# Cross-attention and a quantised feed-forward layer: three 96-row products stacked as 128 + 128 + 32 rows, and x loaded transposed

## The diff under test

The three products over 96 rows (288 in all) become two over 128 rows and one over 32. Operands are stacked for it: `ctx_st` holds the leading part of all 96 channels with the rest of 32 in its first slot, the rest of 64 with the leading part of 64 in the second, and the leading part of the last 32 channels, in four copies, in the third; `at1`, `at2`, `at3` and `wp1`, `wp2`, `wp3` match. The host sends ctx in this form, three slots of 128 rows. The 32-row products of two G tiles and a V' tile read rows 0 to 31, 32 to 63 and 64 to 95 and stand next to each other in the program. x also comes transposed from the host; the mean is taken out of Wq's columns in the setup, and the deviation is the scale of the exponential, so the normalisation, the transposition and the split of x by batch go, and a split by group comes. The order of the work is changed on all engines, G has two PSUM banks, `x2n` and `down_ps` move to free columns of the scores' third bank, and `ht_ps` shares a bank.

```diff
+STACK_1 = [*range(CTX_DIM), *range(32)]
+STACK_2 = [*range(32, CTX_DIM), *range(64)]
+STACK_3 = [*range(64, CTX_DIM)] * 4
...
-        ht_ps, down_ps = free_ps[2], free_ps[2][:, 0:DIM]
-        y_ps, x2t_ps, xnt_ps = (score_ps[:, n, 0:TOKENS] for n in range(3))
+        ht_ps = free_ps[0][:, :].bitcast(BF16)[:, HIDDEN:2 * HIDDEN]
+        y_ps, x2t_ps, down_ps = (score_ps[:, n, 0:TOKENS] for n in range(3))
+        x2n = score_ps[:, 2, S_HEADS[2] * KEYS:S_HEADS[2] * KEYS + DIM]
+        G_BANK = (g_ps, free_ps[2])
...
+            def xt_rest(g, p):
+                pool.wait_ge(xt_hi_done, g + 1)
+                pool.tensor_tensor(xt_lo[:, p, :, :], xt_in[:, :, :], xt_hi[:, p, :, :].bitcast(F32),
+                                   ALU.subtract).then_inc(xt_split, 1)
...
-                        act.activation(part, part, ACT.Exp).then_inc(exp_done, 1)
+                        act.activation(part, part, ACT.Exp, scale=rstd1[:, p, k:k + 1]).then_inc(exp_done, 1)
...
+            def center_wq(half):
+                dve.tensor_reduce(out=wq_sum[:, hs], in_=wq_raw[:, hs, :], axis=AX.X, op=ALU.add)
+                dve.scalar_tensor_tensor(wq_raw[:, hs, :], wq_sum[:, hs].unsqueeze(2).broadcast_to([128, HC, DIM]),
+                                         -1.0 / DIM, wq_raw[:, hs, :], ALU.mult, ALU.add).then_inc(wq_centered, 1)
...
-                pe.matmul(out, at_hi[:, h, :], hi, start=True, stop=False)
-                pe.matmul(out, at_hi[:, h, :], lo, start=False, stop=False)
-                pe.matmul(out, at_lo[:, h, :], hi, start=False, stop=True).then_inc(g_ready, 1)
+            def g_main(bank_, p, h):
+                pe.matmul(out, at1[:, h, :], ctx_st[:, 0, cols], start=True, stop=False)
+                pe.matmul(out, at2[:, h, :], ctx_st[:, 1, cols], start=False, stop=False)
+            def g_rest(bank_, p, h):
+                rows = slice(h % 2 * 32, (h % 2 + 1) * 32)
+                pe.matmul(bank_[:, 0:GCOLS], at3[rows, h // 2, :], ctx_st[rows, 2, p * GCOLS:(p + 1) * GCOLS],
+                          start=False, stop=True).then_inc(g_ready, 1)
...
+                def make_next(m):
+                    two = (2 * m, 2 * m + 1) if next_group(i) else ()
+                    one = fills[m:m + 1]
+                    for n in two:
+                        next_g_main(n)
+                    for f in one:
+                        v_main(*f)
+                    for n in two:
+                        g_rest(G_BANK[n % 2], 1 - p, k * GH + n)
+                    for f in one:
+                        v_rest(*f)
...
+                        if runs(i - 5):
+                            pe.wait_ge(down_added, i - 4)
...
-                make_next_g(0)
-                transpose_h()
-                make_v(*fills[0]) if fills else None
+                make_next(0)
+                if i > 1:
+                    make_scores()
                 transpose_p(0)
                 transpose_p(1)
-                make_next_g(1)
+                make_next(1)
                 transpose_p(2)
                 project()
-                make_next_g(2)
                 transpose_x2()
-                transpose_next_x()
-                make_v(*fills[1]) if fills else None
                 make_down()
+                make_last_v()
+                make_up()
                 make_gate()
-                make_next_g(3)
-                make_up()
```

More of the change, by code:

```diff
@@ L60, in v_last, with load_at @@
     return max(c for c in range(V_CHUNKS) if V_CUTS[c] < (j + 1) * KEYS)
+def load_at(i, j):
+    return (v_last(j) + 1) * HC - 1 if any(f == (v_last(j) + 1) * HC - 1 for f, _ in fills_at(i)) and i < TURN else None
 def v_bank(n):
@@ L107, in sem @@
             return stack.enter_context(nc.semaphore(name))
[L109 to L112, removed]
+        at1 = sb("at1", [128, HEADS, DIM], F32R)
+        at2 = sb("at2", [128, HEADS, DIM], F32R)
+        wp1 = sb("wp1", [128, HEADS, DIM], F32R)
+        wp2 = sb("wp2", [128, HEADS, DIM], F32R)
+        low3 = sb("low3", [128, HEADS, DIM], F32R)
+        at3, wp3 = low3[0:64, 0:HEADS // 2, :], low3[64:96, :, :]
         bo = sb("bo", [128, DIM])
@@ L329, in step @@
                 k, p = j % GROUP, (j // GROUP) % 2
-                if runs(i) and i >= 1:
+                if k == 0 and next_group(i):
+                    sp.wait_ge(xt_split, g + 1)
+                    load_xt(g + 1)
+                if runs(i) and load_at(i, j) is None:
                     load_v(i, j, turn)
@@ L343, in step @@
                         store_v(f, tv)
-                    if i == 0 and f == HC - 1:
+                    if f == load_at(i, j):
                         load_v(i, j, turn)
@@ L391, in ctx_lo_part @@
                 cols = slice(p * GCOLS, (p + 1) * GCOLS)
+                if g == 0:
+                    pool.wait_ge(ident_ready, 2)
+                else:
+                    pool.wait_ge(xt_split, g)
                 pool.wait_ge(ctx_hi_done, g + 1)
-                pool.tensor_tensor(ctx_lo[:, cols], ctx_in[:, p, :], ctx_hi[:, cols].bitcast(F32), ALU.subtract)\
-                    .then_inc(ctx_split, 1)
+                for n, rows in ((0, slice(96, 128)), (1, slice(0, 64))):
+                    rest = ctx_st[rows, n, cols]
+                    pool.tensor_tensor(rest, ctx_in[rows, p, n, :], rest.bitcast(F32), ALU.subtract)\
+                        .then_inc(ctx_split, 1)
+                    pool.wait_ge(ctx_split, 2 * g + n + 1)
             ctx_lo_part(0, 0)
             norm_rstd(0, 0)
-            norm_center(0, 0)
-            norm_scale(0, 0)
+            xt_rest(0, 0)
             ctx_lo_part(1, 1)
@@ L473, in step @@
                         add_bias(1 - p)
+                split_next_g(0)
+                second_scales()
+                split_next_g(1)
+                split_next_g(2)
+                probabilities(0, 0, 12)
+                probabilities(1, 12, HEADS)
+                split_next_g(3)
+                hidden_scale()
             steps(step)
@@ L480, in ctx_hi_part, with xt_lead @@
                 act.wait_ge(ctx_loaded[p], loads * 16)
[L481 to L485, removed]
[L487 to L490 removed]
+                act.activation(ctx_st[:, :, p * GCOLS:(p + 1) * GCOLS], ctx_in[:, p, :, :], ACT.Copy)\
+                    .then_inc(ctx_hi_done, 1)
+            def xt_lead(g, p):
+                act.wait_ge(xt_loaded, (g + 1) * 16)
+                act.activation(xt_hi[:, p, :, :], xt_in[:, :, :], ACT.Copy).then_inc(xt_hi_done, 1)
+            def lead_at(c):
+                hs = slice(c * HC, (c + 1) * HC)
+                for n, at in enumerate((at1, at2)):
+                    act.wait_ge(a_ready, c // 2 * 4 + n * 2 + c % 2 + 1)
+                    act.activation(at[:, hs, :], A_BANK[c // 2 * 4 + n * 2 + c % 2].rearrange("p (h d) -> p h d", h=HC), ACT.Copy,
+                                   scale=SCALE).then_inc(at_hi_done, 1)
             def g_lead(bank_, n, p, h):
@@ L537, in lead_wp @@
                 def lead_wp(c):
-                    act.wait_ge(wp_ready, c + 1)
-                    act.activation(wp_hi[:, c * HC:(c + 1) * HC, :], SETUP[c][0:CTX_DIM, :]
-                                   .rearrange("p (h d) -> p h d", h=HC), ACT.Copy).then_inc(wp_hi_done, 1)
+                    hs = slice(c * HC, (c + 1) * HC)
+                    for n, wp in enumerate((wp1, wp2)):
+                        act.wait_ge(wp_ready, c // 2 * 4 + n * 2 + c % 2 + 1)
+                        act.activation(wp[:, hs, :], WP_BANK[n * 2 + c % 2].rearrange("p (h d) -> p h d", h=HC),
+                                       ACT.Copy).then_inc(wp_hi_done, 1)
                 def exp_scores(n, h0, h1):
@@ L593, in step @@
                 if i == 0:
+                    lead_wp(1)
+                if i == 0:
+                    ctx_hi_part(1, 1, 1)
+                ctx_ahead()
+                if k == 1 and next_group(i):
+                    xt_lead(g + 1, 1 - p)
+                if i == 0:
                     first_g(8, 12)
                 if i == 0:
-                    lead_wp(1)
-                if i == 0:
-                    xt_lead(0, SETUP[3][:, 0:TOKENS], 0)
+                    lead_wp(2)
                 if i == 0:
@@ L601, in step @@
                 if i == 0:
-                    ctx_hi_part(1, 1, 1)
+                    lead_wp(3)
                 if i == 0:
-                    lead_wp(2)
+                    copy_extra(0)
                 if i == 0:
[L606 to L611, removed]
+                    copy_extra(1)
+                if i == 0:
+                    copy_extra(2)
+                if i == 0:
+                    copy_extra(3)
                 copy_next_g(0)
-                copy_early(4)
+                copy_next_g(1)
+                copy_v(*fills[0]) if fills else None
                 copy_pt(0)
                 copy_pt(1)
-                copy_next_g(1)
+                exp_scores(0, 0, 12)
+                copy_ht()
                 copy_pt(2)
```

(182 more changed lines are left out.)

275 lines of the change are left out of this document (132 added, 143 removed).

## The computation

```python
def attention(x, context, Wq, Wk, Wv, Wo, bo):        # 64 batches, 128 tokens, 77 keys
    q, k, v = x @ Wq, context @ Wk, context @ Wv      # 16 heads of 64; context has 96 channels
    attn = softmax(q @ k.T * 64 ** -0.5)              # per head
    return (attn @ v) @ Wo + bo
x = x + attention(layernorm(x), ctx, ...)
# feed-forward 128 -> 512 -> 128: ternary weights; activations rounded to 127 steps of the row's maximum
x = x + down(silu(gate(layernorm(x))) * up(layernorm(x)))
```

## Baseline

| | |
|---|---|
| three runs | 694.57, 694.62, 695.12 us, median 694.62 |
| profiled execution | 695.58 us, span 693.8 us |
| busy | PE 655.3 us (94%), DVE 635.1 (92%), ACT 554.9 (80%), POOL 508.4 (73%) |
| chain that ended last | PE 54%, DVE 21%, POOL 13% |
| one step | score products of two successive steps start at 341.05 and 351.17 us |
| 300 to 400 us, DVE | L649 (split of x) 2.8 us in 10, 276 ns each; L796 279 ns each; idle in all about 5 us |
| 300 to 400 us, PE | L1059 idle 1.2 us before it, for L649; L1037 (projection): 20 in 2.40 us |

### One profiled run, no edit

How to read it: one execution, slowest core, us unless ns; L and a number is a source line. 1 busy time by engine, 2 the same in 40 slices (tenths; PEclk the granted TensorE clock), 3 DMA queues, 4 the chain that set the end, 5 groups by cost and what they waited for, 6 DMA issues and landing times.

```text
span 693.8 us, 14868 instructions
## 1 busy us (share of the span) xinstructions
PE 655.3 (94%) x4539; PEld 568.4 (82%) x4602; DVE 635.1 (92%) x1697; ACT 554.9 (80%) x1322; POOL 508.4 (73%) x794
## 2 busy tenths in 40 slices
PE   8899999999999999999999999999999999999873
PEld 7688888888888888888888888888888888888662
DVE  5759999999999999999999999999999999999984
ACT  5768888888888888888888889888888988898643
POOL 3368778788778878877877887787788778777440
PEclk9889999999999999999999999999999999999985
DMA  6465546555365645546565554656456564556410
GB/s 200 134 144 131 148 132 166 129 155 147 96 170 133 170 125 136 140 121 169 132 159 125 143 155 110 170 133 155 127 129 154 127 169 132 125 136 154 108 53 15
DMA packets 169999, 94.68 MB, mean 136 GB/s; under 512 B 5569, under 2 KB 165185, under 8 KB 169921
## 3 DMA queue, kind: packets, MB, share of 16 engines
q1 hardware_dynamic: 169920, 93.73, 52.6%
HBM read 49.14 MB, written 44.56 MB: 135 GB/s over the span
## 4 chain that ended last, share of the span: by engine, by line
PE 54%; DVE 21%; POOL 13%; issue 7%; ACT 3%; DMA 1%; DVEq 0%; another core or an unknown queue 0%; SPq 0%; POOLq 0%; ACTq 0%
PE score_ps L1037 11%; PE free_ps L1021 6%; POOL prob L419 5%; PE score_ps L1059 4%; PE score_ps L1063 4%; DVE prob L774 4%; PE g_ps L915 4%; POOL g_lo L412 4%; PE score_ps L1060 4%; PE v_ps L987 3%; PE v_ps L988 3%; PE v_ps L989 3%; PE g_ps L917 3%; PE g_ps L916 3%; DVE rowsum L778 3%
## 5 line engine op out<-in xcount | busy, mean ns | idle before, releaser
L412 POOL TENSOR_TENSOR g_lo<-g_full,g_hi 128x308 fp32r<-128x308 f32 x240 | 191.3, 797 | 58.5 <-ACT g_full L518 57.1
L419 POOL TENSOR_TENSOR prob<-prob,rowrcp 128x924 f32<-128x924 f32 (+1 forms) x128 | 162.2, 1268 | 12.0 <-DVE rowrcp L783 12.0
L1037 PE MATMUL score_ps<-vp,prob_t 128*128 128x128 f32 (+1 forms) x1280 | 155.5, 277 | 1.9 <-DVE prob L774 1.9
L1037 PEld LDWEIGHTS score_ps<-vp,prob_t 128*128 128x128 f32 (+1 forms) x1280 | 149.9, 194 | 2.7 <-DVE prob L774 2.7
L494 ACT ACTIVATE g_hi<-g_ps 128x308 fp32r<-128x308 f32 x244 | 106.6, 437 | 11.3 <-PE g_ps L917 5.2
L518 ACT ACTIVATE g_full<-g_ps 128x308 f32<-128x308 f32 x240 | 106.1, 442 | 0.0
L561 ACT ACTIVATE ht<-free_ps 128x512 bf16<-128x512 bf16 x64 | 38.2, 597 | 83.6 <-PE free_ps L1084 83.6
L767 DVE TENSOR_REDUCE rowmax<-score_ps 128x12 f32<-128x924 f32 (+1 forms) x128 | 96.0, 792 | 9.2 <-PE score_ps L1063 9.1
L778 DVE TENSOR_REDUCE rowsum<-prob 128x12 f32<-128x924 f32 (+1 forms) x128 | 95.3, 783 | 8.0 <-ACT prob L546 8.0
L774 DVE TENSOR_TENSOR prob<-score_ps,rowmax 128x924 f32<-128x924 f32 (+1 forms) x128 | 100.8, 789 | 0.0
L526 ACT ACTIVATE vst<-v_ps 122x512 f32<-122x512 f32 (+1 forms) x151 | 94.2, 624 | 7.7 <-PE v_ps L989 7.6
(11 more groups left out here) (117 smaller groups left out, 1449.1 us busy)
## 6 DMA issues: line engine op xcount, KB each, us to landing
vp<-vp_dram SPq DMA_DIRECT2D x64, 576.0 KB, 5.2
vp_dram<-vst SPq DMA_DIRECT2D x64, 308.0 KB
vp_dram<-vst SPq DMA_DIRECT2D x32, 256.0 KB
vp_dram<-vst SPq DMA_DIRECT2D x32, 180.0 KB
x_in<-x_dram SPq DMA_DIRECT2D x16, 256.0 KB, 4.8
vp_dram<-vst SPq DMA_DIRECT2D x32, 128.0 KB
out_dram<-out_sb SPq DMA_DIRECT2D x16, 256.0 KB, 4.7
vp<-vp_dram SPq DMA_DIRECT2D x64, 40.0 KB, 5.2
```

The costliest lines, as they stand in the source:

```text
L412: pool.tensor_tensor(lo, g_full[:, n % 2, :].rearrange("p (b k) -> p b k", b=GROUP), hi.bitcast(F32), ALU.subtract).then_inc(g_split, 1)
L419: pool.tensor_tensor(part, part, rowrcp[:, j % 2, h0:h1].unsqueeze(2) .broadcast_to([128, h1 - h0, KEYS]), ALU.mult).then_inc(p_ready, 1)
L1037: last = pe.matmul(y_ps, prob_t[0:P_ROWS[c], c, :], vp[0:P_ROWS[c], s, c, :], start=(c == 0), stop=(c == P_CHUNKS - 1))
```

## Timing with the edit

The kernel now needs 2.9% more time.

The changed kernel took 715.77 us (median of four runs, 709.21 to 717.20) against 694.60 us on the same chip: a ratio of 1.029, 95% interval 1.0243 to 1.034. The profiled execution took 717.2 us, its span is 715.3 us. The fastest of the four had a mean granted clock of 0.976, the others, from 715.67 us on, 0.963 to 0.965.

The account below looks back on a forecast made before the run. TensorE was taken to bound the middle steps at 10.12 us, VectorE close behind. Saving 0.65 to 0.7 us in 62 steps, some 42 us, less about 3 us for the setup, gave 656 us, between 634 and 684.

Parts of the forecast that it names:

- The setup pays about 3 us: Setup: twice as many A and Wp products and the centring of Wq were to cost about 3 us.
- Three third products should cost one of V, saving 0.5 us a step: TensorE, mid-span steps: 32-row products of two G and one V tile overlap, so 1.1 us become about 0.57.
- VectorE loses some 0.55 us: VectorE, each step: x's split (0.28 us) goes, x2's normalisation falls from 650 towards 280 ns; some 0.55 us less.
- the floor that was forecast: VectorE, each step: about 9.6 us busy, less some 0.55, so a floor near 9.1 us.
- Both engines then stand near 9.4 us a step: Middle steps: TensorE and VectorE both near 9.4 us; 62 steps save 0.65 to 0.7 each, some 42 us.
- the prediction's own sum for TensorE: TensorE, each step of 10.12 us: 0.5 from third products plus x's transposition and wait, together 0.75 us saved.
- The strongest way to a slower time: Steps: 32-row products don't overlap, scores waiting for the down projection's addition stall TensorE 0.4 us; about 710 us; slower: 0.09.

## Looking back

### Why the prediction was wrong

**The main cause** of the slower time is the start, and in it the 32-row third products. Up to the softmax of batch 3 the changed kernel lost 26.7 us; the 54 steps behind it gained 10.7, the end lost 5.5. With the third products alone put back over 128 rows (they repeat the first, so the sum lacks its last 32 rows) the kernel took 701.0 us in place of 715.8, and that softmax came 14.9 us earlier. Most of this is TensorE's clock. At the start each group of G products waits for VectorE's splits and ScalarE's copies; in the changed kernel the granted clock fell behind such waits to 1.2 GHz for 34 us in four stretches, against 10 us in one before. With full rows the first two falls came at the same places but lasted 3.4 us each in place of 6.8 and 13.7, and the other two, behind waits of 0.7 us for ScalarE's copies, did not come, although waits of 0.5 to 0.7 us stand there too: the clock was at 1.00 from 37 to 675 us. With the 32-row products kept and TensorE's waits filled with products of no use it stayed at 1.00, the softmax came 12.2 us earlier and the kernel took 705.6 us; with both, 3.0 us earlier still and 700.9 us. So some 12 of the 14.9 us go with the clock. The Trainium skill, "TensorE: Matmul & The Clock Gate", Part 1, says that the lower clock is the default and that activity releases it; the filled waits, at 1.00 throughout, agree. Why the clock came back later and fell more often with 32-row products stays open.

Against the forecast of 656 us the miss is 60 us: the steps gained 10.7 us where 42 were expected, the start lost 26.7 where 3 were, and the end, which had no term, lost 5.5.

**"The setup pays about 3 us."** This term was off by most: the start lost 26.7 us. Its work was counted at full clock and as if nothing waited for it. The 11.8 us that are left with full rows were not pulled apart. With full rows and the clock kept at 1.00 the first softmax still comes 10.6 us later than before the change and that of batch 3 11.5, so nearly all of it lies ahead of the first softmax. The trace of the changed kernel shows the first G product at 12.79 us in place of 8.72, behind VectorE's centring and more, smaller splits, and three V' tiles in one bank at the end of step 1, each waiting for ScalarE's copy of the one before. Putting the first scores ahead of four V' tiles made the first softmax 6.2 us earlier but that of batch 3 no earlier, and the kernel took 713.5 us; there the place of these tiles did not set the start.

**"Three third products should cost one of V, saving 0.5 us a step."** This step failed, though the overlap is real: the three start within 0.01 us. The evidence for it, the setup's pairs over 64 rows, stood in a row of products of the same kind; it did not show what going from 128 rows to 32 and back costs. In 32 such groups of the middle the first 32-row product comes 0.33 us after the last V' product and the next 128-row one 0.42 us after the 32-row ones: 0.75 us. With full rows the same stretch is 0.23 + 0.14 + 0.14 + 0.23 = 0.74. So three third products cost 0.52 us, as over full rows, and not the 0.23 of one of V. The V' tile that stands alone in every second step takes 0.97 us from its second product to the next one's start, 0.16 of them idle, and 0.75 where GpSimd's multiplication was cut, in place of 0.47. So TensorE lost at least 0.14 us a step where 0.5 was to be saved. The Trainium skill, "TensorEngine Tiling (Array Packing)", Tiling Modes, says that a change of tiling mode drains the engine; the 0.10 us ahead and the 0.19 us behind agree.

**"VectorE loses some 0.55 us."** The size was about right: the split of x went (0.28 us) and the normalisation fell from 650 to 403 ns. But the new order put the hidden layer's rounding under GpSimd's multiplication of the probabilities, and that was overlooked: it took 1185 ns in place of 639, and the gain was gone. From 200 to 500 us VectorE was busy 9.7 us a step before and after; with the multiplication cut in three 9.1, just the floor that was forecast. The rounding lasts until GpSimd's instruction has ended, plus 0.28 us. The Trainium skill, "SBUF — State Buffer", "SBUF: two separate sides", says that VectorE, for operations in a two-port mode or with two inputs from SBUF, and GpSimd share a port pair that one of them holds for a whole instruction while the other blocks; the durations agree, but no trace shows the rounding's mode.

**"Both engines then stand near 9.4 us a step."** That both bind was right, the level was 9.95. Freeing TensorE alone of 0.14 us a step (full rows) left 9.96. Cutting the multiplication alone left 9.93. Both together gave 9.79 and 689.6 us, 0.8% faster than before, in a kernel whose sum lacks 32 rows. Without the 0.5 us that were not saved the prediction's own sum for TensorE is 10.12 - 0.25 = 9.87, near that 9.79. Third products over 96 rows should cost TensorE the same as over 128 and keep the sum whole, since they stood 0.13 and 0.23 us apart before the change; no run shows it. The end, 5.5 us longer, is in part the same hold: there the rounding took 1487 ns (610 to 690 us), and with the cut 4.1 us came back, 2.9 of them in steps 57 to 63.

**"The strongest way to a slower time"** named the 32-row products but put the cost into the steps, with no overlap and the scores waiting for the down projection's sum. They do overlap, the middle was faster than before, and the 710 us that it gave came near the measured time by luck, by another road.

### What to carry over

Products over fewer rows can start together and still save nothing: weigh what they save against the way in and out, here 0.29 us there and back, and gather many of them before switching. Work in a set-up is priced by its waits and by the clock that these leave, not by counting products. When the order of two engines changes, look at which of their operations now meet: an operation of 0.48 us took up to 1.6 us beside an instruction of an engine that it has no semaphore with.

### What the hardware showed

- Going from 128-row to 32-row products cost 0.10 us, going back 0.19 us, with one or with three 32-row products between (clock at 1.00, 308 to 512 columns); three of these started within 0.01 us.
- VectorE's 128x512 fp32 scaling from SBUF to SBUF took 0.28 us plus all that was left of GpSimd's tensor instruction, in all 61 cases where they met, and 0.48 us where they did not. With this cut in three it took 0.50 to 0.63 us on average in place of 1.19.
- At the start, 32-row or 128-row third products made 26.7 or 11.8 us of loss, mostly by the granted clock; products of no use in TensorE's waits won back 12.2 us with 32-row products and 0.3 with 128-row ones.
